# Graph attention: limbs of node terms and maxima summed in PSUM by TensorE instead of by a VectorE reduction

## What was changed

Each limb is now a matmul of its own, and the three accumulate into the same 8 columns of PSUM, so that a group's terms fill 128 columns instead of 384. The accumulation starts with a product of the f32 identity and the edge terms (for the logits), or of the negated identity `less` and the logits (for the distances below the maximum). VectorE's two reductions, the sum with the edge terms and the subtraction of the logits go away, and ScalarE reads the distances from PSUM itself. The edge terms are released by `terms_spread`, and `turn_runs` waits in addition for ScalarE's reading of the distances.

```diff
-                        def spread_sum():
+                        def all_terms():
                             v.wait_ge(terms_spread.h, n + 1)
-                            v.tensor_reduce(dst_terms[:], ps[0][:, P:P + 3 * AG * HEADS].rearrange("p (j k e) -> p j e k", k=3, e=HEADS), AX.X, ALU.add)
-                        def known_terms():
-                            v.wait_ge(edge_terms_in[u].h, 16 * (turn + 1))
-                            v.tensor_tensor(terms[:], edge_terms[:, u], dst_terms[:], ALU.add).then_inc(terms_used.h, 1)
-                        def all_terms():
                             v.wait_ge(rows_in[u].h, 16 * AG * (turn + 1))
-                            v.tensor_tensor(total[:], heads(u)[:, :, :, HD], terms[:], ALU.add)
+                            v.tensor_tensor(total[:], heads(u)[:, :, :, HD], ps[0][:, P:2 * P].rearrange("p (j e) -> p j e", e=HEADS), ALU.add)
...
-                    def distances(n, u):
-                        v.wait_ge(peak_spread.h, n + 1)
-                        v.tensor_reduce(edge_peak[:], ps[2][:, 0:3 * AG * HEADS].rearrange("p (j k e) -> p j e k", k=3, e=HEADS), AX.X, ALU.add)
-                        v.drain()
-                        v.tensor_tensor(below[:], edge_peak[:], logit[:, u % 2], ALU.subtract).then_inc(below_ready.h, 1)
...
+                    v.tensor_scalar(less[:], ident[:], -1.0, None, ALU.mult)
...
-                        node_maxima(n, logits_steps(n + 1, turn_of(q, u, 2), u2) if there(n + 1) else [nothing] * 4)
+                        node_maxima(n, (*logits_steps(n + 1, turn_of(q, u, 2), u2), nothing, nothing) if there(n + 1) else [nothing] * 4)
                         add_sums(q, tiles, range(6, 10))
-                        distances(n, un)
...
-                        a.wait_ge(below_ready.h, n + 1)
-                        a.activation(below_pos[:], below[:], ACT.Relu).then_inc(weigh_step.h, 1)
+                        a.wait_ge(peak_spread.h, n + 1)
+                        a.activation(below_pos[:], ps[2][:, 0:P].rearrange("p (j e) -> p j e", e=HEADS), ACT.Relu).then_inc(weigh_step.h, 1)
...
                         pe.wait_ge(marks_kept.h, 2 * n + 2)
+                        pe.wait_ge(edge_terms_in[u].h, (n - u) * 4 + 16)
+                        pe.matmul(ps[0][:, P:2 * P], ident[:], edge_terms[:, u].rearrange("p j e -> p (j e)"), start=True, stop=False)
                         for b in range(AG):
-                            mm = pe.matmul(ps[0][:, P + 3 * b * HEADS:P + 3 * (b + 1) * HEADS], hot_t[:, u % 2, b, :],
-                                           node_parts[:, bass.ds(tiles[b], 1)].rearrange("p a k e -> p (a k e)"), start=True, stop=True)
+                            for k in range(3):
+                                mm = pe.matmul(ps[0][:, P + b * HEADS:P + (b + 1) * HEADS], hot_t[:, u % 2, b, :],
+                                               node_parts[:, bass.ds(tiles[b], 1), k].rearrange("p a e -> p (a e)"), start=False, stop=(b == AG - 1 and k == 2))
...
                     def turn_runs(n):
                         pe.wait_ge(scanned.h, n + 1)
+                        if not isinstance(n, int) or n > 0:
+                            pe.wait_ge(weigh_step.h, n)
...
                         pe.wait_ge(peaked.h, n + 1)
+                        pe.matmul(ps[2][:, 0:P], less[:], logit[:, u % 2].rearrange("p j e -> p (j e)"), start=True, stop=False)
                         for b in range(AG):
-                            mm = pe.matmul(ps[2][:, 3 * b * HEADS:3 * (b + 1) * HEADS].rearrange("p (k e) -> p k e", k=3),
-                                           hot_t[:, u % 2, b, :], upper(peak[:])[:, :, :, b + 1], start=True, stop=True)
+                            for k in range(3):
+                                mm = pe.matmul(ps[2][:, b * HEADS:(b + 1) * HEADS], hot_t[:, u % 2, b, :], upper(peak[:])[:, k, :, b + 1],
+                                               start=False, stop=(b == AG - 1 and k == 2))
```

More of the change, by code:

```diff
@@ L2075, in attend @@
             starts = sb("starts", [P, 2, P], F32, ctx)
-            terms = sb("terms", [P, AG, HEADS], F32, ctx)
+            less = sb("less", [P, P], F32, ctx)
             total = sb("total", [P, AG, HEADS], F32, ctx)
@@ L2085, in attend @@
             node_parts = sb("node_parts", [P, NT, 3, HEADS], BF16, ctx)
-            dst_terms = sb("dst_terms", [P, AG, HEADS], F32, ctx)
             run_best = sb("run_best", [P, AG, HEADS], F32, ctx)
-            edge_peak = sb("edge_peak", [P, AG, HEADS], F32, ctx)
             unmet = sb("unmet", [P, AG], F32, ctx)
@@ L2093, in attend @@
             changes = sb("changes", [P, HEADS * (AG + 1) + 1], F32, ctx)
-            below = sb("below", [P, AG, HEADS], F32, ctx)
             below_pos = sb("below_pos", [P, AG, HEADS], F32, ctx)
@@ L2100, in attend @@
             starts_in = [sem(f"starts_in{k}") for k in range(2)]
-            terms_used = sem("terms_used")
             changes_free, changes_set = sem("changes_free"), sem("changes_set")
@@ L2107, in attend @@
             cand_set, met, peaked, peak_spread = sem("cand_set"), sem("met"), sem("peaked"), sem("peak_spread")
-            below_ready, weighed, weigh_step = sem("below_ready"), sem("weighed"), sem("weigh_step")
+            weighed, weigh_step = sem("weighed"), sem("weigh_step")
             growth_ready, shrink_ready = sem("growth_ready"), sem("shrink_ready")
@@ L2141, in _ @@
                         if n >= 4:
-                            sp.wait_ge(terms_used.h, n - 3)
+                            sp.wait_ge(terms_spread.h, n - 3)
                         sp.dma_start(edge_terms[:, u].rearrange("p j e -> p (j e)"), ee_table[:, n * AG * HEADS:(n + 1) * AG * HEADS]).then_inc(edge_terms_in[u].h, 16)
@@ L2162, in logits_steps @@
                     def logits_steps(n, turn, u):
-                        def spread_sum():
+                        def all_terms():
                             v.wait_ge(terms_spread.h, n + 1)
-                            v.tensor_reduce(dst_terms[:], ps[0][:, P:P + 3 * AG * HEADS].rearrange("p (j k e) -> p j e k", k=3, e=HEADS), AX.X, ALU.add)
-                        def known_terms():
-                            v.wait_ge(edge_terms_in[u].h, 16 * (turn + 1))
-                            v.tensor_tensor(terms[:], edge_terms[:, u], dst_terms[:], ALU.add).then_inc(terms_used.h, 1)
-                        def all_terms():
                             v.wait_ge(rows_in[u].h, 16 * AG * (turn + 1))
-                            v.tensor_tensor(total[:], heads(u)[:, :, :, HD], terms[:], ALU.add)
+                            v.tensor_tensor(total[:], heads(u)[:, :, :, HD], ps[0][:, P:2 * P].rearrange("p (j e) -> p j e", e=HEADS), ALU.add)
                         def leaky():
                             v.scalar_tensor_tensor(logit[:, u % 2], total[:], SLOPE, total[:], ALU.mult, ALU.max).then_inc(logit_set.h, 1)
-                        return spread_sum, known_terms, all_terms, leaky
+                        return all_terms, leaky
                     def logits(n, turn, u):
@@ L2307, in begin @@
                         candidates(0, [nothing] * 3)
-                        node_maxima(0, logits_steps(1, 0, 1))
-                        v.drain()
-                        distances(0, 0)
+                        node_maxima(0, (*logits_steps(1, 0, 1), nothing, nothing))
                         run_maxima(1, 0, 1)
```

## The computation

```python
ft = (feat @ W_fc).reshape(N, H, D)
eh = jnp.einsum('nhd,hd->nh', ft, attn_h)
et = jnp.einsum('nhd,hd->nh', ft, attn_t)
ee = jnp.einsum('ehd,hd->eh', fe, attn_e)
e = jax.nn.leaky_relu(eh[src] + ee + et[dst], negative_slope=0.2)
e_max = jax.ops.segment_max(e, dst, num_segments=N)
ex = jnp.exp(e - e_max[dst])
denom = jax.ops.segment_sum(ex, dst, num_segments=N)
msg = ft[src] * (ex / denom[dst])[:, :, None]
rst = jax.ops.segment_sum(msg, dst, num_segments=N) + bias[None, :, :]
```

## Where the time went without the edit

| | before |
|---|---|
| time, median of 3 | 6694.5 us |
| the profiled execution's own time | 6694.32 us |
| its span | 6692.5 us |
| TensorE busy | 4654.0 us (70%) |
| VectorE busy | 2852.2 us (43%) |
| ScalarE busy | 2399.4 us (36%) |
| GpSimd busy | 3449.5 us (52%) |

### Profiler output for the unedited kernel

The page is one execution under the profiler, slowest core; times in us unless marked ns, Lnnn a source line. Parts: engine busy times, 40 slices in busy tenths (PEclk is TensorE's granted clock), DMA queues, the critical chain, the costliest instruction groups (busy, mean ns, idle before and its releaser), DMA issues. The chain is left out here.

```text
span 6692.5 us, 93745 instructions
## 1 busy us (share of the span) xinstructions
PE 4654.0 (70%) x21018; PEld 3442.7 (51%) x21019; DVE 2852.2 (43%) x7367; ACT 2399.4 (36%) x6214; POOL 3449.5 (52%) x3588
## 2 busy tenths in 40 slices
PE   2666666656666666566666765999955777776799
PEld 1555555544343333344444454999944555555566
DVE  4333333333333333333333362333346777777745
ACT  2333333333333333233333332444434444444222
POOL 3666666656666665666666624222235666666101
PEclk7777777777777777667776657999977777777899
DMA  6444444434445454344444434222143333333201
GB/s 192 114 112 113 114 112 114 113 108 120 124 125 126 126 125 120 100 119 121 120 118 119 120 114 134 36 36 36 35 126 88 94 94 95 94 95 95 71 1 39
DMA packets 510737, 678.99 MB, mean 101 GB/s; under 512 B 210941, under 2 KB 398326, under 8 KB 510486
## 3 DMA queue, kind: packets, MB, share of 16 engines
q0 software_dynamic: 179904, 468.85, 28.5%
q1 hardware_dynamic: 330710, 208.81, 10.7%
HBM read 537.26 MB, written 140.05 MB: 101 GB/s over the span
## 5 line engine op out<-in xcount | busy, mean ns | idle before, releaser
L980 POOL DMA_INDIRECT rows<-node_rows,psrc x2496 | 2361.2, 946 | 1398.6 <-issue 595.3
L1220 PE MATMUL ps<-rows,hot 128*128 128x257 f32 x4992 | 1907.6, 527 | 1005.3 <-issue 608.7
L1045 DVE TENSOR_TENSOR shared<-shared,ps 128x257 f32 x2496 | 1056.6, 423 | 2300.8 <-issue 913.9
L1220 PEld LDWEIGHTS ps<-rows,hot 128*128 128x128 f32 x4992 | 1181.3, 261 | 1590.4 <-issue 936.7
L2154 POOL DMA_INDIRECT rows<-attn_table,psrc x832 | 787.3, 946 | 560.5 <-issue 211.4
L1152 ACT ACTIVATE hot<-iota_f,pdl 128x128 f32<-128x128 f32 x2496 | 776.9, 389 | 261.3 <-issue 190.0
L2461 PE MATMUL ps<-rows,hot 128*128 128x264 f32 x1664 | 641.4, 543 | 237.9 <-issue 126.4
L2461 PEld LDWEIGHTS ps<-rows,hot 128*128 128x128 f32 x1664 | 409.4, 262 | 383.0 <-issue 167.9
L1790 POOL DMA_INDIRECT resid<-feat,slot_node x105 | 165.0, 1571 | 621.9 <-DVE feat L1805 619.0
L2276 DVE TENSOR_TENSOR sums<-sums,ps 128x264 f32 x832 | 356.9, 429 | 229.4 <-remote 109.9
L1907 PEld LDWEIGHTS ps<-feat 128*128 128x128 f32 x3360 | 392.7, 192 | 8.4 <-DVE feat L1834 2.4
(11 more groups left out here) (457 smaller groups left out, 4942.9 us busy)
## 6 DMA issues: line engine op xcount, KB each, us to landing
slot_rows<-blank SPq DMA_DIRECT2D x450, 130.0 KB
rows<-node_rows,psrc POOLq DMA_INDIRECT x2496
feat<-in_edge_attr_dram SPq DMA_DIRECT2D x832, 32.0 KB
feat<-slot_rows SPq DMA_DIRECT2D x105, 130.0 KB
rows<-attn_table,psrc POOLq DMA_INDIRECT x832
node_rows<-shared SPq DMA_DIRECT2D x99, 128.5 KB
w<-in_L_ffn_W_dram SPq DMA_DIRECT2D x8, 1024.0 KB
shared<-in_L_ffn_W_dram SPq DMA_DIRECT2D x8, 1024.0 KB
```

The lines of the kernel that those rows point to most:

```text
L980: g.indirect_dma_start(rows[:, n % RING, :], None, tables[k % 2], bass.IndirectOffsetOnAxis(ap=psrc[:, n:n + 1], axis=0)).then_inc(row_sem ...
L1045: v.tensor_tensor(row, row, ps[banks(k, i)[h * G + b]][:, 0:F + 1], ALU.add).then_inc(added.h, 1)
L1220: pe.matmul(ps[cycle[s]][:, 0:F + 1], hot[:, 2 * half + h, b, :], rows[:, slot, :], start=True, stop=True).then_inc(aggregated.h, 1)
```

## On the chip

Change in run time: +3.9%.

The changed kernel takes 6960.96 us, the median of 8 runs (6948.67 to 6971.73), against 6695.55 us before (8 runs): a ratio of 1.0391, interval 1.038 to 1.0403. It is slower by 265 us. The profiled execution has a span of 6942.8 us, where it was 6692.5 us.

A forecast was written before the change was run, and what follows sets the result against it. Bound: the attention stage's VectorE-TensorE exchange in TensorE's fixed order. Terms +4.5 us and peaks +2.1 us, followed through that order, end a group 3.1 us later, 161 us over 52 groups: 6850 us, range 6745 to 6955.

The forecast's parts named there:

- TensorE's longer work inside its fixed order: Attention stage: what lengthens TensorE inside its fixed order moves a group's end; +3.1 us a group; slower given 0.87.
- the sum: Forecast's chain through one attention group in TensorE's order: end moves from 5424.8 to 5427.9, +3.1 us, 161 us over 52.
- the node terms grow by 4.5 us a group, paced by the register: Node-term matmuls on TensorE: 32 more at 0.13 us each, plus 0.3 us for the identity product, 4.5 us.
- the maxima's products, with fixed addresses, grow by 2.1 us: Peak matmuls on TensorE: 1.8 us for added limbs at 0.056 us each, plus 0.3 us for the identity product.
- the peaks and the turned logits end 3.0 us after pair sums 6 to 9: TensorE after pair sums 6 to 9, which run to 5418.5: peaks and turned logits claimed to end at 5421.5.
- the terms end late but start where they did, 8.6 us into the group: Node terms on TensorE: claimed to end near 5414.9 instead of 5410.4, by their 4.5 us growth, no later start priced.
- VectorE's wait in the middle of the maxima delays the group: VectorE in the node maxima: came to the terms at 5412.06, so now waits 3 us for them.
- The other side: Node terms: register-addressed limbs cost only 0.056 us each, end at 5411.5; 0.5 us a group gained, 6669 us; faster given 0.09.

## Looking back

### Why the prediction was wrong

The prediction said slower by about 155 us, 6850 us with a range up to 6955 us; it came to 6960.96 us. The direction and the main mechanism, TensorE's longer work inside its fixed order, were right; the sum was short by about 110 us.

**Main cause of the measured outcome.** TensorE works its instructions in a fixed order, and the node terms, now 48 products a group of 16 pairs instead of 16, stand in the middle of that order. Their operand is addressed by a register, and such a product starts only every 0.12 us: 5.8 us instead of 2.1 us for each of 52 groups. With fixed addresses for all of them (other nodes' terms, the same work otherwise) the kernel took 6769 us, and 6777 us with fixed addresses for 15 of 16 pairs, against 6949 us for the whole change on the scale of the same runs, where the kernel before takes 6687 us: 172 to 180 of the 262 us hang on that step by register. The change of the node terms alone cost 209 us. A second cost, 94 us, hangs on a late copy, told below. The two overlap and do not add: with fixed addresses a group with a late copy took only 0.9 us more than one without (26.2 and 25.3 us), by register 3.1 us more (30.3 and 27.2 us).

**Step: the node terms grow by 4.5 us a group, paced by the register.** Held. In a group of the changed kernel the identity product and the 48 products took 6.3 us up to the start of the pair sums behind them, where the 16 took 2.0 us: 4.3 us more, 3.7 us of it for the limbs.

**Step: the maxima's products, with fixed addresses, grow by 2.1 us.** Oversized. In the changed kernel these products take 2.2 us from the first of them to the turning of the logits, where they took 0.7 us: 1.5 us more. The change of the maxima alone cost 84 us, 1.6 us for each of 52 groups, though it took a reduction and a subtraction off VectorE's path to the weights. Late copies of the turned marks rose in that run from 7 to 21 of 49 groups, but the groups without one grew as much, from 23.9 to 25.6 us. The sum also has a slip of 0.3 us the other way: it lets the peaks and the turned logits end 3.0 us after pair sums 6 to 9, which the peaks alone fill (0.89 and 2.1 us).

**Step: the terms end late but start where they did, 8.6 us into the group.** This is the step that failed. In 30 of 49 groups they start 3 to 4 us later, because TensorE waits for ScalarE's copy of the second half of the turned marks, the 0/1 matrices `hot_t` (3.85 us in the group read); before the change the copy was late in 7 of 49. With those marks turned ahead of pair sums 0 to 3, and nothing else moved, no copy was late and the kernel took 6855 us, 168 us above its kernel before and 94 us less than the change as made. So the sum priced the longer work, and put at nothing a wait that stood already in the trace of before, where TensorE waited 30.5 us for this copy, and that stands at 99.1 us after. What makes the copy late more often is not shown. It is not the length of the term products alone: with all of them at fixed addresses 34 of 49 copies were late.

**How near the sum was without that wait.** It gave 161 us, and the kernel without late copies lost 168 us. That nearness is partly luck. The sum took its 3.1 us a group from one group of 24.98 us, where the mean of 49 was 24.2 us, and ended the new group at 28.1 us, where the mean without late copies was 27.5 us; the two errors, 0.8 and 0.6 us, nearly cancel. Before the change groups lasted up to 26.7 us, and the seven with a late copy took 26.0 us in the mean against 23.9 us for the others: the spread between groups was a sign of the wait that was missed.

**Step: VectorE's wait in the middle of the maxima delays the group.** The wait is there (223.7 us over 49 groups, 4.6 us each, about 3 us forecast), but it is not the main thing that delays. With VectorE's logit steps moved behind the maxima, the maxima were ready 7 us before their products in the group read, and the kernel took 6932 us, about 20 us less than the whole change. The chain of the sum ran through TensorE's order anyway, so its number hardly suffered from this.

**The other side.** The rival, cheap limbs by register, needed 0.056 us a product; they took 0.12 us. Even with products at one per 36 ns the kernel stayed 82 to 87 us above the one before, so that rival would not have made it faster either.

**Left open.** The mean granted clock of TensorE between 5100 and 6200 us was 0.76 before, 0.71 after the change, and 0.75 with the turned marks made earlier. No run separates its share. The pair sums, TensorE's largest work there, do not show it: 629.8 us in all after the change, 641.4 us before.

### What to carry to other kernels

Before splitting one small product into three, look at how its operand is addressed: by a fixed address an extra product of 8 columns cost 31 to 36 ns here, by a register 0.12 us, the full step again. Price an addition to an engine with a fixed order by what stands behind it in that order, and test a wait seen on another engine by moving that engine's step before blaming it. And when a stage's periods differ from each other before the change, find out what makes the long ones: here a wait in 7 of 49 groups became one in 30, and a third of the loss.

### What the runs showed of the hardware

Pacing of TensorE by the register step: products of 24 columns (16 in 2.08 us) and of 8 columns (48 in 5.77 us) both start 0.12 to 0.13 us apart when their address comes from a register, at either size; the trace has one register step of 46 ns ahead of each. With fixed addresses 48 of 8 columns took 1.71 us, 36 ns each, and the peak products 1.42 us for 46, 31 ns each. The Trainium skill, "TensorE: Matmul & The Clock Gate", section "Wait — 56ns, not 53.3ns?", says that starts of small matmuls never come closer than about 25 ns; the trace agrees, with 31 and 36 ns for the fixed ones.

What a semaphore says and what the records say differ by microseconds. In one group of the changed kernel the turned marks' records end at 5591.63 us (5590.57 + 1.06), and those of pair sums 4 and 5 behind them at 5593.34 (5592.18 + 1.16); yet ScalarE's copy, which waits for the marks, starts at 5595.92 after 6.73 us idle, and VectorE's addition of pairs 4 and 5 starts within 0.3 us of it:

```profile
5595.92 1.02 ACT L2339 ACTIVATE hot_t<-ps 128x1024 bf16<-128x1024 bf16 x1 [6.73 <-remote]
5596.14 0.94 DVE L2256 TENSOR_TENSOR sums<-sums,ps 128x264 f32 x2 [2.93 <-remote]
```

Two engines were released together, 2.6 us and more after the last record of TensorE, and ScalarE 4.3 us after the end of the records that it waits for. A gap of 2.2 us follows the peak products (records end 5609.49, ScalarE starts at 5611.66 with "remote"). The Trainium skill, "Perfetto Trace Analysis", section "Tensor Engine Instruction (MATMUL, LD_WEIGHTS)", says that TensorE's end times are a model and that the semaphore moves only once PSUM has acknowledged the writes; that fits the direction. Why the gap is 2 to 4 us behind runs of small products with fixed addresses and about 0.2 us behind the register-addressed term products (records end 5603.54, VectorE starts at 5603.73) was not tried and stays open. It matters: with the marks turned earlier the gap was still there (records end 5605.84, the copy starts at 5609.68), but the copy then came 5.1 us into the group, ahead of its need, and the kernel took 94 us less.
